# Attention's scores and the running maximum's score pieces on 64-row tiles of TensorE

**Profiler page.** The page is one execution under the profiler, slowest core; times in us unless marked ns, Lnnn a source line. Parts: engine busy times, 40 slices in busy tenths (PEclk is TensorE's granted clock), DMA queues, the critical chain, the costliest instruction groups (busy, mean ns, idle before and its releaser), DMA issues.

```text
span 1208.5 us, 24536 instructions
## 1 busy us (share of the span) xinstructions
PE 999.8 (83%) x8420; PEld 583.0 (48%) x8488; DVE 822.0 (68%) x1933; ACT 588.2 (49%) x984; POOL 408.9 (34%) x594
## 2 busy tenths in 40 slices
PE   4865799988656999889988899889888899898892
PEld 1542233335532333357774333357774333287892
DVE  6335978765779787755778787753778787046774
ACT  1432065666320656755442556665442556755561
POOL 3330011225310114255531114255531353223771
PEclk8786899999868999999999999999999999989996
DMA  3503231143032000331250000331250010031422
GB/s 111 162 2 90 72 121 62 66 141 102 8 101 65 13 4 18 103 109 27 54 155 15 20 3 16 100 102 36 56 153 18 13 30 16 11 92 59 121 69 83
DMA packets 66142, 78.50 MB, mean 65 GB/s; under 512 B 12694, under 2 KB 47766, under 8 KB 65766
## 3 DMA queue, kind: packets, MB, share of 16 engines
q1 hardware_dynamic: 60134, 64.86, 18.8%
q0 software_dynamic: 5888, 12.07, 4.1%
HBM read 52.12 MB, written 27.92 MB: 66 GB/s over the span
## 4 chain that ended last, share of the span: by engine, by line
PE 47%; DVE 27%; issue 7%; ACT 7%; DVEq 4%; POOL 4%; DMA 3%; SPq 1%; POOLq 0%; ACTq 0%
DVE MXP L1448 9%; PE PS L816 9%; PE PS L799 7%; PE PS L741 6%; PE PS L861 5%; ACT WORK L1053 4%; PE PS L640 3%; PE PS L623 2%; PE PS L660 2%; PE PS L870 2%; PE PS L647 2%; DVE WORK L1709 1%; PE PS L668 1%; PE PS L744 1%; POOL out_rows L1185 1%
## 5 line engine op out<-in xcount | busy, mean ns | idle before, releaser
L1053 ACT ACTIVATE WORK<-PS 128x1024 f32<-128x1024 f32 (+3 forms) x384 | 292.1, 813 | 278.0 <-PE PS L799 277.1
L1448 DVE TENSOR_REDUCE MXP<-PS 128x1 f32<-128x512 f32 (+3 forms) x608 | 360.9, 656 | 57.9 <-PE PS L741 21.8
L1145 POOL TENSOR_SCALAR_AFFINE_SELECT WORK<-WORK 128x256 f32<-128x256 f32 (+1 forms) x384 | 189.2, 501 | 577.7 <-ACT WORK L1053 477.6
L741 PE MATMUL PS<-KS,QS 128*128 128x512 bf16 (+3 forms) x726 | 218.2, 339 | 44.2 <-DVE MXP L1448 30.5
L799 PE MATMUL PS<-QS,KS 128*128 128x512 bf16 (+3 forms) x742 | 174.5, 329 | 15.1 <-ACT WORK L1053 9.9
L816 PE MATMUL PS<-WORK,VS 128*9 128x512 f32 (+3 forms) x1536 | 161.3, 492 | 7.8 <-POOL WORK L1145 6.9
L741 PEld LDWEIGHTS PS<-KS,QS 128*128 128x128 bf16 x768 | 75.3, 99 | 187.5 <-DVE MXP L1448 143.2
L1185 POOL DMA_INDIRECT out_rows<-WORK,SCATTER x92 | 94.8, 1031 | 118.6 <-ACT WORK L1083 107.6
L799 PEld LDWEIGHTS PS<-QS,KS 128*128 128x128 bf16 x768 | 64.9, 98 | 91.5 <-ACT WORK L1053 45.9
L744 PE MATMUL PS<-CSTB 128*128 128x128 bf16 x512 | 102.3, 227 | 3.0 <-DVE MXP L1448 1.9
L1018 ACT COPY WORK<-PS 128x512 f32<-128x512 f32 x128 | 74.3, 589 | 49.1 <-PE PS L623 49.0
(11 more groups left out here) (218 smaller groups left out, 1386.0 us busy)
## 6 DMA issues: line engine op xcount, KB each, us to landing
q_parts<-PARTS SPq DMA_DIRECT2D x48, 128.0 KB, 2.3
QS<-q_parts SPq DMA_DIRECT2D x64, 96.0 KB
KS<-k_parts SPq DMA_DIRECT2D x64, 96.0 KB
QS<-q_parts SPq DMA_DIRECT2D x64, 64.0 KB
KS<-k_parts SPq DMA_DIRECT2D x64, 64.0 KB
k_parts<-PARTS SPq DMA_DIRECT2D x24, 128.0 KB, 2.5
KS<-out_rows SPq DMA_DIRECT2D x6, 512.0 KB, 6.0
XT<-in_x_cols SPq DMA_DIRECT2D x4, 512.0 KB, 3.6
```

Source lines behind the costliest of these rows:

```text
L741: last = nc.tensor.matmul(PS[:, bank, m * n:(m + 1) * n], QS[:, 2 * g + j // 2, tile(qt)], KS[:, 4 * g + j, k0:k0 + n], start=True, stop=n ...
L1053: nc.scalar.activation(probs[:, at % 2, 2 * pair:2 * pair + 2, 0:n], PS[:, 2 * pair:2 * pair + 2, 0:n], ACT.Exp, scale=SCALE).then_inc(exp ...
L1145: pool.affine_select(out=v, in_=v, compare_op=ALU.is_ge, fill=0.0, base=0, pattern=[[0, heads], [1, P]], channel_multiplier=-1).then_inc(d ...
L1448: nc.vector.tensor_reduce(MXP[:, slot, heads[0]:heads[0] + len(heads), qt], src, AX.X, ALU.max).then_inc(ring_read, 1)
```

**Starting point.**

| What | Before |
| --- | --- |
| Median of 3 runs | 1210.38 us (1208.54 to 1210.39) |
| The profiled execution: time, span | 1210.21 us, 1208.5 us |
| TensorE (PE) busy | 999.8 us, 83% |
| VectorE (DVE) busy | 822.0 us, 68% |
| ScalarE (ACT) busy | 588.2 us, 49% |
| Mean granted clock of TensorE | 0.928 |
| Pieces, L741: matmuls busy; the masks, L744 | 218.2 us; 102.3 us |
| Scores, L799; values, L816: matmuls busy | 174.5 us; 161.3 us |
| Reductions of pieces, L1448 | 360.9 us, 608 of them |
| Exponentials, L1053 | 292.1 us, 384 of them |

**Computes.**

```python
def _attention(x, wq, wk, wv, wo):
    B, S, _ = x.shape
    q = (x @ wq).reshape(B, S, HEADS, HEAD_DIM).transpose(0, 2, 1, 3)
    k = (x @ wk).reshape(B, S, HEADS, HEAD_DIM).transpose(0, 2, 1, 3)
    v = (x @ wv).reshape(B, S, HEADS, HEAD_DIM).transpose(0, 2, 1, 3)
    q = q * cos + _rotate_half(q) * sin
    k = k * cos + _rotate_half(k) * sin
    scores = jnp.einsum('bhqd,bhkd->bhqk', q, k) * scale
    causal = jnp.triu(jnp.ones((S, S), bool), k=1)
    scores = jnp.where(causal, -jnp.inf, scores)
    attn = jax.nn.softmax(scores, axis=-1)
    out = jnp.einsum('bhqk,bhkd->bhqd', attn, v)
    out = out.transpose(0, 2, 1, 3).reshape(B, S, EMBED)
    return out @ wo

x = L0_attn_x
x = _layernorm(x + _L0_attn_ref(x, ...), axis=-1)      # linear attention, causal, by a scan
h = x + _attention(_rmsnorm(x, g1), wq, wk, wv, wo)
y = h + _moe(_rmsnorm(h, g2), w_router, wg, wu, wd)    # 8 experts, the best 2 of each token
return _layernorm(x + y, axis=-1)
```

**Modification.**

`stack(head)` picks the 51 rows of one head, from partition 0 or 64, and scores and pieces contract over these alone, so that the matmuls of even heads take the upper 64-row tile of the array and those of odd heads the lower one. Two heads in one piece are now both even or both odd, (0, 2) and (1, 3), and where four heads of 128 columns made one piece there are two pieces of two: 40 pieces a group. The mask of 128 columns can't be made by an identity with 64 rows, so it is added in two halves of 64 columns, each with its own left operand and a shared triangle. `max_plan` spreads the pieces in attention so that groups 1, 2 and 3 end at steps 9, 20 and 30.

```diff
--- before.py
+++ after.py
@@ -88,7 +88,8 @@
             out += [(qt, (j,), 0, HALF, False, 0) for j in range(J)]
         n = (qt % 4 + 1) * P
         per = HALF // n
-        out += [(qt, tuple(range(j, min(j + per, J))), (qt // 4) * HALF, n, True, 1) for j in range(0, J, per)]
+        heads = ((0, 2), (1, 3)) if per > 1 else ((0,), (1,), (2,), (3,))
+        out += [(qt, some, (qt // 4) * HALF, n, True, 1) for some in heads]
     return out
 
 
@@ -117,7 +118,7 @@
 A_EXP, A_MAX0, A_PHI = 42, 43, 43
 E_EARLY = 2
 MAX_IN_EXPERTS = 50
-A_MAX, MAX_ATT_STEPS = 2, 28
+A_MAX, A_ENDS = 2, (9, 20, 30)
 A_GAP, A_WEIGHTS = 1, 3
 A_SLOTS = tuple(range(26, 34))
 A_LAST = 4
@@ -131,8 +132,12 @@
 def max_plan():
 
     where = [("experts", n, MAX_IN_EXPERTS * (n - E_MAX + 1) / (SLOTS - E_MAX)) for n in range(E_MAX, SLOTS)]
-    rest = G * len(PIECES) - MAX_IN_EXPERTS
-    where += [("attend", n, MAX_IN_EXPERTS + rest * (n + 1 - A_MAX) / MAX_ATT_STEPS) for n in range(A_MAX, A_JOBS[0])]
+    from_, at = MAX_IN_EXPERTS, A_MAX
+    for g, end in enumerate(A_ENDS):
+        to = (g + 2) * len(PIECES)
+        where += [("attend", n, from_ + (to - from_) * (n + 1 - at) / (end - at)) for n in range(at, end)]
+        from_, at = to, end
+    where += [("attend", n, to) for n in range(at, A_JOBS[0])]
     plan, done, turn = {}, 0, None
     for phase, n, target in where:
         pieces, finished = [], None
@@ -312,7 +317,9 @@
         fill = CST[:, C_FILL:C_FILL + NT].rearrange("p (o j) -> p o j", o=1)
         up_to = CST[:, C_UPTO:C_UPTO + E * E].rearrange("p (e f) -> p e f", e=E)
         slot_index = CST[0:1, C_SLOT:C_SLOT + TILES].rearrange("p (i o) -> p i o", o=1)
-        eye_b, bias_b, before_b, ones_b, lane_b = (CSTB[:, i, :] for i in range(5))
+        before_b, ones_b, lane_b = (CSTB[:, i, :] for i in range(2, 5))
+        later_b = [CSTB[64 * o:64 * o + 64, :, :].rearrange("p i n -> p (i n)")[:, 2 * P + 64 * o + 1:2 * P + 64 * o + 65]
+                   for o in range(2)]
         edge = CST[:, C_EDGE:C_EDGE + TILES + 1].rearrange("p (o i) -> p o i", o=1)
         row_of = CST[:, C_ROW:C_ROW + 1]
         MREM = LG[0:J * NT, 0:2, :, :].rearrange("p a t e -> p (a t e)")
@@ -346,6 +353,10 @@
 
         def tile(t):
             return slice(t * P, (t + 1) * P)
+
+        def stack(head):
+
+            return slice(64 * (head % 2), 64 * (head % 2) + ROWS + 3)
 
         def four(t, n):
             return t[:, 4 * n:4 * n + 4, :]
@@ -738,11 +749,12 @@
                                 pe.wait_ge(index_read, b)
                     bank = ring_bank(b, ("piece", g, i))
                     for m, j in enumerate(heads):
-                        last = nc.tensor.matmul(PS[:, bank, m * n:(m + 1) * n], QS[:, 2 * g + j // 2, tile(qt)],
-                                                KS[:, 4 * g + j, k0:k0 + n], start=True, stop=not causal)
-                        if causal:
-                            last = nc.tensor.matmul(PS[:, bank, (m + 1) * n - P:(m + 1) * n], eye_b, bias_b,
-                                                    start=False, stop=True)
+                        last = nc.tensor.matmul(PS[:, bank, m * n:(m + 1) * n], QS[stack(j), 2 * g + j // 2, tile(qt)],
+                                                KS[stack(j), 4 * g + j, k0:k0 + n], start=True, stop=not causal)
+                        for h in range(2 * causal):
+                            rows, c = slice(64 * (j % 2), 64 * (j % 2) + 64), (m + 1) * n - P + 64 * h
+                            last = nc.tensor.matmul(PS[:, bank, c:c + 64], CSTB[rows, h, :], later_b[j % 2],
+                                                    start=False, stop=h == 1)
                     last.then_inc(piece_full, 1)
 
             def turn_max(b, g):
@@ -796,8 +808,8 @@
                 elif b > 1:
                     pe.wait_ge(y_copied, (b - 1) * TILES)
                 for m in range(2):
-                    last = nc.tensor.matmul(PS[:, 2 * pair + m, 0:n], KS[:, 4 * g + 2 * pair + m, tile(kt)],
-                                            QS[:, 2 * g + pair, qb * HALF + q0:(qb + 1) * HALF],
+                    last = nc.tensor.matmul(PS[:, 2 * pair + m, 0:n], KS[stack(m), 4 * g + 2 * pair + m, tile(kt)],
+                                            QS[stack(m), 2 * g + pair, qb * HALF + q0:(qb + 1) * HALF],
                                             start=True, stop=True)
                 last.then_inc(st_full, 1)
 
@@ -1445,7 +1457,7 @@
                     dve.wait_ge(piece_full, b * G * NPC + idx + 1)
                     bank = 5 + RING["piece", g, i] % BANKS
                     src = PS[:, bank, 0:n * len(heads)].rearrange("p (m k) -> p m k", k=n)
-                    nc.vector.tensor_reduce(MXP[:, slot, heads[0]:heads[0] + len(heads), qt], src,
+                    nc.vector.tensor_reduce(MXP[:, slot, heads[0]:heads[-1] + 1:2, qt], src,
                                             AX.X, ALU.max).then_inc(ring_read, 1)
                 if finished is not None:
                     dve.drain()
@@ -1793,7 +1805,9 @@
         np.tile(P * np.arange(TILES + 1, dtype=np.float32), (P, 1)),
         np.arange(P, dtype=np.float32)[:, None],
     ], axis=1)
-    causal = np.where(np.arange(P)[None, :] <= np.arange(P)[:, None], 0.0, -1e30)
+    row, query = np.arange(P)[:, None] % 64, np.arange(P)[None, :]
+    masks = [np.where((row > 0) & (row == query + 1), -1e30, 0.0),
+             np.where(row == np.where(query < 64, 0, query - 63), -1e30, 0.0)]
     arrays = {
         "x_rows": x,
         "x_cols": x.T,
@@ -1804,7 +1818,7 @@
         "cols": np.stack([a["L0_attn_bq"], a["L0_attn_bk"], a["L0_ffn_g1"], a["L0_ffn_g2"]], axis=1),
         "rows": np.tile(np.concatenate([a["L0_attn_bk"], a["L0_attn_bv"], a["L0_attn_bo"]]), (P, 1)),
         "consts": consts,
-        "consts_b": np.stack([np.eye(P), causal, np.triu(np.ones((P, P)), 1), np.ones((P, P)),
+        "consts_b": np.stack([*masks, np.triu(np.ones((P, P)), 1), np.ones((P, P)),
                              np.tile(np.arange(P), (P, 1))]).astype(bf16),
         "stack_rows": np.stack([np.zeros((3, H // 2, T)), np.ones((3, H // 2, T))]).astype(bf16),
         "rope": rope_tables(),
```

**Effect.** Run time went up by 0.74%.

| | Before | Changed |
| --- | --- | --- |
| Median | 1209.09 us (20 runs) | 1220.26 us (20 runs, 1207.7 to 1244.86) |
| Ratio | | 1.0074, 95% interval 1.0056 to 1.0091 |
| Mean granted clock, median over the runs | 0.929 (23 runs) | 0.867 |
| Profiled execution, span | 1208.5 us | 1214.2 us |

The ratio is taken from the changed kernel's runs within 1.5% of its fastest, 16 of the 20; the median of all 20, in the table, is 0.92% over.

The account below looks back on a forecast made before the run. The prediction took VectorE, with its reductions and waits for each piece, to limit the gain beside a nearly full TensorE. 9 us per batch, 36 over four, plus 0 to 6 beside the experts, taken as 30 net, gave 1180 us (1155 to 1204).

Parts of the forecast that it names:

- The granted clock is 0.98 to 1.00, so it offers nothing: In attention beside the maximum's pieces and behind it: TensorE's granted clock is 0.98 to 1.00, so no gain from it.
- A pair of scores overlaps, which halves them, 11 of 25.9 us in the first part: Attention's score matmuls on 64-row tiles: pairs overlap, saving about 11 of 25.9 us beside the maximum's pieces, 7 behind them.
- The limit is VectorE; the first part goes from 72 to about 66 us, the second gains 3, 9 us a batch: Attention beside the maximum's pieces: VectorE's 58.03 us become about 60, 72 us become some 66; behind it, 3 us gained.
- 30 us net out of terms of 36 and 0 to 6: Whole kernel: 36 us from attention over four batches, 0 to 6 beside the experts, taken as 30 us net.
- The second mask matmul costs up to 7 us in the first part, taken as even with the pieces' gain: Attention beside the maximum's pieces: 72 masks' added weight loads of 98 ns cost up to 7 us; pieces roughly even.
- Beside the experts 0 to 6 us, partly eaten: Single pieces beside the experts: gain of 0 to 6 us in all, partly eaten by 32 added pieces' reductions.
- The way to slower that the forecast named: Row tiles don't overlap or shape changes empty TensorE; 512 mask matmuls cost about 0.05 us each: about 1235 us; slower 0.09.

**Why the prediction was wrong.**

The forecast was 1180 us, between 1155 and 1204, with a chance of 0.87 for faster; the changed kernel's median is 1220.26 us, and its ratio to the kernel before 1.0074.

**The main cause of the outcome: the granted clock.** With the matmuls on 64-row tiles, TensorE runs at half clock (1.2 in place of 2.4 GHz) for much of the time before and at the start of each attention. Before attention that costs nothing that shows; in the first head group (steps 0 to 11) it does, and the tiles' gain elsewhere doesn't pay for it. With the very same instructions, but 128 rows until the second head group begins, the kernel took 1209.18 us (1.0003 of the kernel before) where the changed kernel took 1222.9 us (1.0095) on the same chip. In the profiled executions of the two, the first head groups of the four attentions took 136.0 us with 16.2 at half clock against 149.4 us with 89.0. It is the clock and not the tiles as such: steps 4 to 11 of the first batch, always on tiles, took 21.4 us in an execution that had the full clock there (of the kernel that issues the score matmuls of the pieces beside the experts twice) and 26.6 us in the changed kernel, with 16.3 of them at half clock, while the same work on 128 rows at full clock took 23.2 us. The changed kernel's median clock over its runs is 0.867, before 0.929, and its runs follow their clock: 1207.7 us at 0.883, 1223.7 us at 0.863, 1244.86 us at 0.842.

**"The granted clock is 0.98 to 1.00, so it offers nothing": the step that failed, by putting the clock's cost at nothing.** The clock was read as a number of the stretch, safe because it was high, and not as something that the change could lower. It stood at 0.98 to 1.00 in attention with all matmuls on 128 rows, and already at 0.79 in the 48 us ahead of the second attention. With the pieces on 51 rows that stretch ran at 0.54 on average; with the same number of pieces on 128 rows it ran at 0.77, TensorE being busy 28.27 us there instead of 34.06 (a matmul of 512 columns takes 0.60 us at half clock, 0.39 at full). Issuing each of those pieces' score matmuls twice on its tile left the clock at 0.52, so it wasn't more matmuls on the tile that were missing. What exactly the chip looks at isn't shown by these runs.

**"A pair of scores overlaps, which halves them, 11 of 25.9 us in the first part": the overlap is right, its size is not.** Two matmuls of 512 columns take 0.39 us together, 0.59 before, and start 3 ns apart instead of 216: a third less, not half. In the first part of the second batch's attention the scores' busy time went from 25.9 to 22.0 us, 4 us in place of 11. In its steps 16 to 23, at full clock, it is 6.73 us on tiles and 8.09 for the same matmuls on 128 rows. The Trainium skill, "TensorEngine Tiling (Array Packing)", "Theoretical Speedup", gives up to twice the speed for contractions of at most 64 rows. The trace lies within that: a pair alone is 1.5 times as fast, since its second matmul added 0.21 us and now adds nothing.

**"The limit is VectorE; the first part goes from 72 to about 66 us, the second gains 3, 9 us a batch": right in kind, too large even at full clock.** Measured, at a clock of 0.93 and 0.97, the first part went to 70.9 us and the second stayed at 51.0. Steps 16 to 23 of the second batch's attention, first with the changed instructions on 128 rows, then the changed kernel, both at full clock:

```profile
438.90:461.50 22.60, 21.47 (x190) 9.32 (x189) 19.11 (x40) 13.43 (x18) 3.20 (x8) 1.00 0.01 3
439.10:460.20 21.10, 19.04 (x192) 7.40 (x188) 18.80 (x39) 13.35 (x18) 3.20 (x8) 1.00 0.01 3
```

TensorE lost 2.4 us of work and the stretch 1.5 us; then VectorE is busy 18.80 of 21.10 us, and its reductions hold 40.7% of the profile's chain of work that ended last there, for 5.0% on 128 rows. Without tiles, groups 2 to 4 of the four attentions took 354.3 us before and 354.5 us with all the changed instructions on 128 rows; with tiles, 342.4 us in the one execution that had only 9.7 us at half clock there (the pieces beside the experts stood on 128 rows in it). That is 3 us a batch for three of four head groups, where nine for all four had been forecast. The Trainium skill says the same of tiling in "TensorEngine Tiling (Array Packing)", "PSUM Bottleneck": it speeds up TensorE but not the emptying of PSUM, which can become the limit. The trace agrees, by VectorE's 18.80 of 21.10 us.

An estimate of what the clock alone cost: 1.0059 of the kernel before, or 1216 us, for the instructions on 128 rows, less 12 us for groups 2 to 4 and less 4 times the 1.8 us of steps 4 to 11 (23.2 to 21.4 us, measured in one batch) gives about 1197 us, had the tiles kept the clock of 128 rows. Of the 40 us between forecast and measurement some 23 are then the clock's and 17 the gain's, taken too large. The forecast also took 30 us net out of terms of 36 and 0 to 6, with no figure for the added reductions.

**"The second mask matmul costs up to 7 us in the first part, taken as even with the pieces' gain": not the main cause.** On 128 rows the halves cost 5.4 us in the whole kernel (1209.64 to 1215.05 us). On tiles, with one mask matmul in place of two (which leaves half of the mask out), the kernel stayed at 1.0081 of before, not to be told from the changed kernel's 1.0074 and 1.0095. In steps 16 to 23 both took 21.1 us at full clock.

**"Beside the experts 0 to 6 us, partly eaten": about right.** The rest of the span outside attention's exponentials took 726.4 us before and 724.9 us after, although much of the time before attention was at half clock: VectorE is busy 42 of the last 49 us there, and the slower TensorE costs no time that shows.

**The way to slower that the forecast named** (no overlap, or costly changes of tile shape, 1235 us) didn't come about: the overlap is there, and with tiles from the second head group on, the switches between shapes cost less than the tiles bring (347.2 us for groups 2 to 4, against 354.5 on 128 rows).

**What stays open.** The new deadlines and grouping lengthened the first head groups from 127.7 to 133.9 us already on 128 rows, with 15.5 us at half clock for 3.5, though the whole kernel lost no more than 0.25%. Of these 6.2 us, 2.6 lie in steps 4 to 11, at full clock in both, where VectorE's reductions are busy 72.8 us for 67.7; the other 3.6 lie in steps 0 to 3, where all the half clock is. Why the clock falls there oftener on 128 rows with the new plan isn't shown. Scores alone on tiles made the kernel 0.39% slower at a clock of 0.916: the first groups took 134.0 us for 127.7, with the loss in steps 0 to 3 (41.8 us for 35.7), of which 21.4 us were at half clock for 3.5. Why a kernel on tiles gets the lower clock isn't shown by any run. Nor do the tiles keep the clock whole later on: in groups 2 to 4, 9.7 to 35.6 us were at half clock, for 0 to 3.4 with scores and pieces on 128 rows.

**What to carry to other kernels.**

Moving matmuls onto row tiles lowered TensorE's granted clock here, so read the clock row after such a change as well as before. A stretch where that row already sways, as the one ahead of each attention did, is where to look first, though only this kernel shows it. Here the tiles paid in head groups 2 to 4 (354.5 to 347.2 us) and cost 6 to 15 us in the first, against 135.5 us on 128 rows; used from the second group on alone, they only brought the kernel back to its old time (1.0003). And ask which engine has the next turn: in steps 16 to 23 TensorE gave up 2.4 us and the stretch got 1.5 us shorter, with VectorE then at 18.80 of 21.10 us.

**What the runs showed of the hardware that was not expected.**

- The same number of instructions with the same columns, equal times of VectorE (42 us), but a granted clock of 0.77 with the pieces on 128 rows and 0.54 on 51 rows, in the 48 us before the second attention. Over all kernels that stretch ran at 0.71 to 0.81 with the pieces on 128 rows (six executions) and at 0.52 to 0.56 with them on tiles (four).
- With each piece's score matmul issued twice on its tile (254 matmuls in that stretch for 194) the clock there was 0.52.
- Raising the clock ahead of attention didn't carry over. With 128 rows up to attention and tiles from its first step on, the first head group ran at 0.66 and took 37.9 us; in the changed kernel, which came in at 0.54 and 0.56, it ran at 0.86 in one execution and 0.68 in another, and took 33.8 and 37.5 us.
- Two matmuls on the two row tiles, into different PSUM banks, start 3 ns apart and end together.
